# Order of two products on TensorE: squared modulation by squared weights, and the first chunk of x by w_cond

### What is the reference?

```python
def _L0_cond_ref(Efou, y, weight):
    ys = y * scale                                   # scale = 1/sqrt(512)
    d = rsqrt(einsum('bi,io->bo', ys * ys, weight * weight) + EPS)
    out = einsum('bsi,io->bso', Efou * ys[:, None, :], weight) * d[:, None, :]
    return out

x = x + attn(cond(x, cond_1024, w_cond), w_qkv, w_out)      # 16 heads, window of 128
x = x + ffn(recurrence(x, cond_1024, Wx, Wh, b), W1, b1, W2, b2)
```

### What does the change do?

The four fp32 products of the squares are issued behind item `cTA0` instead of ahead of it. With them moves the wait for the squares; the wait for the `lo` part of `w_cond` stands ahead of `cTA0` as it did. No instruction of another engine changes.

```diff
                     if item.name == "cTA0":
+                        pe.wait_ge(w_lo, 1)
+                    if item.name == "cTA1":
 
                         pe.wait_ge(setup_dve, YS_SQUARED)
                         for k in range(DC):
                             pe.wait_ge(w_squared, k + 1)
                             last = nc.tensor.matmul(ps[:, 2, :], ys_rows[:, k, :], w_sq[:, k, :], start=(k == 0), stop=(k == DC - 1))
                         last.then_inc(setup_pe, 1)
-                        pe.wait_ge(w_lo, 1)
```

### Where does the old version spend its time?

The page is one execution under the profiler, slowest core; times in us unless marked ns, Lnnn a source line. Parts: engine busy times, 40 slices in busy tenths (PEclk is TensorE's granted clock), DMA queues, the critical chain, the costliest instruction groups (busy, mean ns, idle before and its releaser), DMA issues.

```text
span 389.5 us, 6989 instructions; the slowest of 8 cores (384.7 to 389.5 us)
## 1 busy us (share of the span) xinstructions
PE 366.6 (94%) x2678; PEld 327.5 (84%) x2678; DVE 247.5 (64%) x734; ACT 178.0 (46%) x552; POOL 45.6 (12%) x56
## 2 busy tenths in 40 slices
PE   1999989999999888999999999999999999999993
PEld 1599868797778667999999999999998888888872
DVE  0675686756888522688888888888889732333222
ACT  1656546244445434466555656565665233132210
POOL 3700082122223500000000000000000500000000
PEclk9999999999999998899999999999999999999997
DMA  7982000000019501920000000000001000000003
GB/s 216 300 178 99 3 1 2 0 2 2 2 32 314 198 2 44 285 103 3 2 0 3 0 2 3 1 2 2 1 2 28 2 1 0 2 0 0 2 2 114
DMA packets 11385, 18.97 MB, mean 49 GB/s; under 512 B 3952, under 2 KB 3952, under 8 KB 10832
## 3 DMA queue, kind: packets, MB, share of 16 engines
q1 hardware_dynamic: 10464, 17.66, 15.4%
q10 hardware_dynamic: 800, 0.53, 0.5%
q0 software_dynamic: 80, 0.26, 0.3%
HBM read 17.40 MB, written 1.05 MB: 47 GB/s over the span
## 4 chain that ended last, share of the span: by engine, by line
PE 83%; DVE 6%; ACT 4%; issue 3%; DMA 2%; ACTq 0%; DVEq 0%
PE ps L1423 25%; PE ps L1217 12%; PE ps L1219 11%; PE ps L1218 11%; PE ps L1428 9%; PE ps L1354 3%; ACT probs L737 2%; DMA x_nat<-xseq 2%; PE ps L1383 2%; PE ps L1410 2%; PE ps L1318 1%; PE ps L1296 1%; PE ps L1292 1%; DVE row_max L954 1%; PE ps L1364 1%
## 5 line engine op out<-in xcount | busy, mean ns | idle before, releaser
L1423 PE MATMUL ps<-states,w_h_hi 128*128 128x276 f32 (+1 forms) x560 | 137.4, 342 | 1.6 <-DVE states L1029 1.6
L1428 PE MATMUL ps<-states,w_h_lo 128*128 128x138 f32 (+1 forms) x526 | 120.3, 229 | 0.0
L1423 PEld LDWEIGHTS ps<-states,w_h_hi 128*128 128x128 f32 x560 | 104.8, 192 | 2.0 <-issue 1.3
L1428 PEld LDWEIGHTS ps<-states,w_h_lo 128*128 128x128 f32 x526 | 102.4, 195 | 0.0
L761 ACT ACTIVATE states<-pre 128x138 fp32r<-128x138 f32 (+1 forms) x140 | 44.7, 319 | 58.3 <-DVE pre L1022 51.1
L1029 DVE TENSOR_TENSOR states<-pre,states 128x138 fp32r<-128x138 f32 (+1 forms) x144 | 42.8, 297 | 10.9 <-ACT pre L764 10.4
L1016 DVE TENSOR_TENSOR pre<-ps,xp 128x138 f32<-128x138 f32 (+1 forms) x140 | 38.7, 297 | 13.8 <-PE ps L1428 13.7
L779 ACT ACTIVATE hid_tmp<-ps,b_T 128x512 f32<-128x512 f32 x16 | 18.8, 1178 | 57.4 <-PE ps L1219 57.4
L764 ACT ACTIVATE pre<-pre 128x138 f32<-128x138 f32 (+1 forms) x140 | 42.2, 302 | 0.0
L1022 DVE TENSOR_TENSOR pre<-pre,ps 128x138 f32<-128x138 f32 (+1 forms) x140 | 40.9, 292 | 1.2
L737 ACT ACTIVATE probs<-ps,neg_max 128x128 f32<-128x128 f32 x68 | 24.0, 365 | 34.7 <-DVE neg_max L955 29.9
(11 more groups left out here) (205 smaller groups left out, 699.4 us busy)
## 6 DMA issues: line engine op xcount, KB each, us to landing
w_raw<-w SPq DMA_DIRECT2D x8, 1024.0 KB, 14.1
stage_probs<-w_cond SPq DMA_DIRECT2D x4, 256.0 KB, 7.5
stage_own<-w_qkv SPq DMA_DIRECT2D x1, 1024.0 KB, 10.5
stage_q<-w_qkv SPq DMA_DIRECT2D x1, 1024.0 KB, 12.8
stage_v<-w_qkv SPq DMA_DIRECT2D x1, 1024.0 KB, 15.2
stage_probs<-w_out SPq DMA_DIRECT2D x8, 128.0 KB, 3.5
stage_own<-w_x SPq DMA_DIRECT2D x1, 1024.0 KB, 8.1
w_h_raw<-w_h SPq DMA_DIRECT2D x1, 1024.0 KB, 7.7
```

The costliest lines, as they stand in the source:

```text
L1423: nc.tensor.matmul(sums[m][:, :, cols], w_h_hi[:, k, m * P:(m + 1) * P], now[:, k, :, cols], start=(taken[m] == 0 and not lo_was_first), s ...
L1428: last = nc.tensor.matmul(sums[m][:, 0, cols], w_h_lo_sb[:, k, m * P:(m + 1) * P], now[:, k, 0, cols], start=False, stop=(taken[m] == DC))
```

### How long did it take before?

| | before |
|---|---|
| time, median of 3 | 401.57 us |
| times | 401.72, 391.06, 401.57 us |
| profiled execution: time | 391.26 us |
| profiled execution: span of the slowest core (core 2) | 389.5 us |
| TensorE busy | 366.6 us (94%) |
| VectorE busy | 247.5 us (64%) |
| ScalarE busy | 178.0 us (46%) |
| GpSimd busy | 45.6 us (12%) |
| TensorE's share of the chain that ended last | 83% |
| granted TensorE clock, mean of core 2 | 0.985 |

### What was predicted before the run?

TensorE was taken to bound the kernel; the exposed wait, slow `cTA0` and later squares start `cTA2` near 29.0 instead of 22.51, so +6.4 us on the median of 401.57 gives 407.9 us, range 396.3 to 409.5.

### What happened to the run time?

| | before | after |
|---|---|---|
| time, median | 401.64 us (4 runs) | 397.89 us (4 runs) |
| lowest, highest | 391.06, 403.45 us | 397.73, 398.56 us |
| profiled execution: time | 391.26 us | 398.02 us |
| profiled execution: span of the slowest core | 389.5 us (core 2) | 396.2 us (core 4) |
| mean span of the eight cores | 387.0 us | 393.5 us |

The kernel became slower by 1.8%, 7.0 us on 391.1. The medians alone would say the opposite: most executions of before were disturbed by a state in which the chip runs slower, and the ratio leaves those out. In later comparisons the kernel before took 390.9 us (median of 11).

What follows compares the result with a forecast made beforehand.

Steps and rivals of the forecast that it cites:

- the hole: TensorE ahead of `cTA0`: nothing to do from about 12.8 to 17.0 us, until the `lo` part of `w_cond` is ready.
- late factor: Ahead of `cTA2`: demodulation factor waits for the squares, `cTA0`'s bank comes free near 29.0, `cTA2` starts 6.4 us late.
- the half pace: TensorE after idling: `cTA0`'s twelve matmuls about 0.38 us each, 4.5 us; then the squares, some 3.8 us, ending near 25.3.
- the same sum: Whole kernel: +6.4 us, 1.6%, added to the median 401.57 for 407.9 us, or to the lowest run 391.06 for 397.5.
- the slack of 0.75 us: Kernel before: `cTA0`'s bank came free at 21.76 us and `cTA2` started at 22.51, with 0.75 us of slack.
- No absorption: Behind `cTA2`: one chain of TensorE products and splits shifts along; no transfer or GpSimd work at a fixed hour absorbs the delay.
- The way to over 2%: TensorE at half pace through all eight squares passes, cooling again behind `cTA1`: 3 to 4 us more, 411.5 us; chance 0.14.

### Why was the prediction right?

It forecast a kernel slower by 6.4 us, inside 2%. The change cost 7.0 us (ratio 1.0178, interval 1.0158 to 1.0198), by the hole and the late factor that it named; one term, the half pace, was sized too low for the squares, and it was older than the hole that it was put down to. The time itself is a weaker hit. The point was 407.9 us, counted from the median of 401.57, and 397.89 was measured, 10 us less; counted from the lowest run the same sum gave 397.5. The range of 396.3 to 409.5 was drawn to hold both.

**The main cause.** The squares needed only what was there at 12.9 us, and their 5 us covered the time in which VectorE made the `lo` part of `w_cond` (ready at 16.97 us). `cTA0` needs that part, so with `cTA0` first TensorE waited 4.06 us for it, with nothing to do, and came back to full pace later. With that hole alone, in the old order (the wait for the `lo` part put ahead of the squares), the kernel took 396.07 us against 390.9 (ratio 1.0129): 5.0 of the 7.0 us.

**The hole.** The time with nothing to do was forecast at 4.2 us; measured 4.06 on five cores and 3.97 on the other three. Both ends of it hang on the transposes, on TensorE and by way of ScalarE and VectorE, so it is the same on all cores though their last transposes start up to 2.6 us apart.

**The half pace.** Forecast: twelve matmuls of `cTA0` at 0.38 us, 4.5 us, the squares 3.8. Measured on core 2: 0.35 us each, 4.33 us (17.00 to 21.33), the squares about 4.6 (21.33 to 25.91). The squares are the mis-sized term, by 0.8 us: two of their eight passes took 0.85 us and the third 0.52 (starts 21.33, 22.18, 23.04, 23.56), where 3.8 us leave room for one slow pass. It differs by core: the squares took from 3.59 to 4.53 us in one execution, and on two cores the full pace was back within `cTA0` (3.87 and 3.97 us). Counted together, the half pace adds 12 x 0.16 and 2 x 0.42 + 0.1 us after, 2.8 us, and 4 x 0.42 = 1.7 us before, where the first four passes of the squares had it: 1.1 us net. With the hole filled by products that nobody reads the kernel took 395.58 us against 390.9 (ratio 1.0101, interval 1.0080 to 1.0122), so 3.1 us of the cost came back by the ratio, whose interval alone is 0.8 us either way, and 2.3 by the medians. The traces say 2.3 as well: on the mean of eight cores `cTA0` took 2.37 us instead of 4.23 and the squares 3.59 instead of 4.02, as the filling takes the slow passes on itself.

**Where the half pace comes from.** The forecast put it down to the idle time: TensorE, started from rest, is slow. The hole did not bring it. The transposes ahead of the hole already came 0.21 us apart, where later ones of the same size came 0.11 us apart, and in the kernel before the squares followed them with no hole and still had four passes at 0.85 us. TensorE had not yet reached full pace when the hole began, and the idle 4 us did not bring it nearer: behind them core 2 worked 6.2 us more at half pace (17.00 to about 23.2), where before it worked 3.5 us at half pace behind the same transposes (12.76 to about 16.3). Busy with products that nobody reads, it was at full pace before `cTA0` began, on all eight cores (on core 2 from the third of six passes, 14.83 us). The price of `cTA0` came out right because the level is the same either way. Whether a hole of 4 us behind work at full pace would bring the half pace is open: no run here has one.

On core 2 `cTA2` starts 6.99 us later, counted from the transposes (6.7 on the mean of eight cores). Of that 4.06 us are the hole, 1.34 the wait at the bank, 1.1 the net half pace. The last 0.5 us lie at the edges of the two waits, where matmuls no longer overlap (the first one behind the hole was followed by the next after 0.52 us, the others after 0.35); this was not tried apart.

The rows give the level: 416 columns in 0.347 us (starts 17.87 to 18.56, two matmuls) are 1.2 columns a nanosecond, that of 1.2 GHz; 0.19 us are near that of 2.4 GHz. The column of the granted clock shows 1.00 all the while. The Trainium skill ("TensorE: Matmul & The Clock Gate", section "Wait — 56ns, not 53.3ns?") puts the distance of two starts at the number of columns divided by 1.2 GHz when the engine is cold, which the 0.35 us bear out. The same page ("What's actually happening") lets the moment of the change of pace differ between runs of one kernel; what the trace shows is a difference between the cores of one execution, the 3.59 to 4.53 us of the squares.

**The late factor.** `cTA2` writes the PSUM bank of `cTA0`, which comes free only when the demodulation factor has been applied to it, and the factor hangs on the squares. Forecast: the bank comes free 3.7 us behind the squares, `cTA1` runs meanwhile and does not cover it, and the slack of 0.75 us is used up. Measured: 3.5 us (25.91 to 29.42), a wait of 1.34 us. With no hole and the old order, but the signal that the squares are done given only behind `cTA0`, the same 1.34 us appeared and the kernel took 393.37 us against 390.9, +2.1 us by the ratio of 1.0054; about 0.2 of it is the small product that carries the signal. The hole with its half pace (5.0 us) and the late factor (1.9 to 2.1) add up to about the whole of 7.0.

**No absorption.** Forecast, and so it was: 6.8 us of delay at the first scores and 6.9 at the last instruction, both counted from the transposes on the mean of eight cores. Nothing behind `cTA2`, no transfer and no GpSimd work at a fixed time, took up the delay.

**The way to over 2%.** The strongest rival to the forecast had TensorE at half pace through all eight passes and cold again in the wait behind `cTA1`. Neither came: the last five passes were at 0.43 us, and behind the wait of 1.34 us the matmuls of `cTA2` came 0.19 us apart at once (29.77, 29.96 us).

### What carries over to other kernels?

Before swapping two products on one engine, write beside each what it waits for and when that is ready: the one that needs less belongs in the hole ahead of the one that needs more, even if the total of work stays the same. Then look at who waits for the first one's result: a product whose result passes through other engines should be followed by enough independent work to cover that way. A hole in TensorE that falls before the engine has reached full pace costs more than its length: here about 1 us more than its 4 us, as the half pace lasted longer. Such a hole is to be counted with the matmuls that follow it, less what they would have lost to the half pace anyway.

### What did the runs show of the hardware that was not expected?

The granted clock stood at 1.00 in every stretch of the hole and of the half pace; only the distances of starts (0.35 against 0.19 us, 0.85 against 0.43 us, and 0.21 against 0.11 us for the transposes) show it. And a rest of 1.34 us, with work at full pace ahead of it (the last squares and `cTA1`, 23.56 to 28.1 us), did not bring the half pace back. The rest of 4.06 us was followed by it for some 6 us (17.00 to about 23.2), but the transposes ahead of that rest were at half pace too, so the two rests are no comparison of their lengths alone.
